# Mixture-of-experts loop: tiles of 256 slots in place of 512, channel chunks in pairs, rings of four

### What does this kernel compute?

```python
def _L0_ffn_ref(x, router_w, w1, w2, w3):
    flat = x.reshape(-1, C)
    probs = jax.nn.softmax(flat @ router_w.T, axis=-1)
    topk_probs, topk_idx = jax.lax.top_k(probs, TOP_K)
    topk_probs = topk_probs / (jnp.sum(topk_probs, axis=-1, keepdims=True) + 1e-09)
    gates = jnp.einsum('nk,nke->ne', topk_probs, one_hot(topk_idx))
    h1 = jnp.einsum('nc,ehc->neh', flat, w1)
    h3 = jnp.einsum('nc,ehc->neh', flat, w3)
    h = jax.nn.silu(h1) * h3
    y = jnp.einsum('neh,ech->nec', h, w2)
    out = jnp.einsum('ne,nec->nc', gates, y)

x = x + conv(layernorm over channels(x))      # a, b, gate, a 64 x 64 product for each channel, output matrix
t = tokens of x
t = t + _L0_ffn_ref(layernorm(t), ...)
```

### What was edited?

- A tile has 256 slots; there are (16384 - 8) // 256 + 8 = 71 of them, in rounds of four with a last round of three. Each tile needs two gathers and two scatters. Rings of weights and rows have four places.
- Two channel chunks of 256 slots lie side by side in one bank, so SiLU and the product are done once for two chunks (three pairs in a tile); each of the three pairs has its own two banks.
- The last chunk has 42 channels. It is computed in two parts of 128 slots that lie on partitions 0 to 63 and 64 to 127; the w2 rows of it are stored on both halves, and the rest of the bank is zero.
- ScalarE copies both halves of the output as they are; a matmul with the matrix "fold" (two identities one above the other) transposes and adds them. VectorE's addition is gone.
- Each tile still copies one whole expert's weights into the ring (640 + 64 columns in place of 640 + 128, and w2).

```diff
-TILE = 512
+TILE = 256
...
-W13 = CH * P + 2 * TP
+W13 = CH * P + TP
 TAIL_AT = CH * P
 HALF = TILE // 2
+PAIRS = NCH // 2
...
-UNROLL = 3
-ROUNDS = NT // UNROLL
+UNROLL = 4
+ROUNDS = -(-NT // UNROLL)
+LAST = NT - (ROUNDS - 1) * UNROLL
...
-        silu_buf = [carve(TILE) for _ in range(2)]
+        silu_buf = [carve(BANK) for _ in range(PAIRS)]
...
-        h_tail = sb("h_tail", [P, TILE])
-        y_both = sb("y_both", [P, 2 * TILE])
-        y_top, y_sum = y_both[:, 0:TILE], y_both[:, TILE:2 * TILE]
+        zeros = sb("zeros", [P, H])
+        fold = sb("fold", [P, C])
+        y_both = sb("y_both", [P, 4 * TILE])
+        y_halves = [y_both[:, i * TILE:(i + 1) * TILE] for i in range(2)]
...
-        h_buf = [h_mem[:, c * TILE:(c + 1) * TILE] for c in range(CH)]
+        h_buf = [h_mem[:, i * BANK:(i + 1) * BANK] for i in range(PAIRS)]
...
+                for at in (0, TP):
+                    ins = a.copy(w2_all[at:at + TAIL, 2 * pr:2 * pr + 2, CH, :],
+                                 src[at:at + TAIL, CH * P:NCH * P].rearrange("p (e c) -> p e c", e=2))
+                ins.then_inc(s_w2ev, 1)
...
-            def silu(r, j, c, first):
-                gi = r * (UNROLL * NCH) + (NCH * j + c)
-                act.wait_ge(m_h, gi + 1)
-                if not (first and NCH * j + c < 2):
-                    act.wait_ge(m_hd, gi - 1)
-                if c < CH:
-                    a.activation(silu_buf[c % 2], ps[:, 2 * (c % 2), :], ACT.Silu).then_inc(m_s, 1)
-                else:
-                    a.activation(silu_buf[c % 2][0:TP, :].rearrange("p (i n) -> p i n", i=2), tail_banks(0, TP, c),
-                                 ACT.Silu).then_inc(m_s, 1)
-
-            def top(r, j, n):
-                act.wait_ge(m_y, r * (UNROLL * NCH) + NCH * j)
-                if n is None or n > 0:
-                    act.wait_ge(m_ys, r * UNROLL + j - 1)
-                a.copy(y_top[0:C, :], ps[0:C, 4, :]).then_inc(m_top, 1)
-
-            def tile(r, j, first, last):
-                for c in range(NCH):
-                    silu(r, j, c, first)
-                    if c == 1 and not (first and j == 0):
-                        top(r, j, j - 1 if first else None)
+            def silu(r, j, p):
+                act.wait_ge(m_h, r * (UNROLL * PAIRS) + (PAIRS * j + p + 1))
+                a.activation(silu_buf[p], ps[:, 2 * p, :], ACT.Silu).then_inc(m_s, 1)
+
+            def y_copy(r, j, first):
+                act.wait_ge(m_y, r * (UNROLL * PAIRS) + PAIRS * j)
+                if not (first and j < 3):
+                    act.wait_ge(m_yt, r * UNROLL + j - 2)
+                a.copy(y_halves[(j - 1) % 2], ps[:, 6, 0:TILE]).then_inc(m_ys, 1)
+
+            def tile(r, j, first):
+                for p in range(PAIRS):
+                    silu(r, j, p)
+                    if p == 0 and not (first and j == 0):
+                        y_copy(r, j, first)
...
+            v.tensor_tensor(fold[:, :], ident[:, 0:C], ident[:, C:P], ALU.add)
...
+            dve.wait_ge(s_w2ev, E // 2)
+            for part in range(2):
+                note(v.memset(ps[part * TP:(part + 1) * TP, 4:6, BANK - (part + 1) * HALF:BANK - part * HALF], 0.0))
...
-                v.tensor_copy(x_tile[j][:, :], ps[:, 5, :]).then_inc(m_xc, 1)
+                v.tensor_copy(x_tile[j][:, :], ps[:, 7, 0:TILE]).then_inc(m_xc, 1)
...
-            def hidden(r, j, c, first):
-                gi = r * (UNROLL * NCH) + (NCH * j + c)
-                dve.wait_ge(m_s, gi + 1)
-                if c == CH:
-                    if not (first and j == 0):
-                        dve.wait_ge(m_y, r * (UNROLL * NCH) + NCH * j)
-                    v.tensor_tensor(h_tail[0:TP, :].rearrange("p (i n) -> p i n", i=2),
-                                    silu_buf[c % 2][0:TP, :].rearrange("p (i n) -> p i n", i=2), tail_banks(TP, 2 * TP, c),
-                                    ALU.mult).then_inc(m_hd, 1)
-                    return
+            def hidden(r, j, p, first):
+                dve.wait_ge(m_s, r * (UNROLL * PAIRS) + (PAIRS * j + p + 1))
                 if not (first and j == 0):
-                    dve.wait_ge(m_y, r * (UNROLL * NCH) + NCH * (j - 1) + c + 1)
-                v.tensor_tensor(h_buf[c], silu_buf[c % 2], ps[:, 2 * (c % 2) + 1, :], ALU.mult).then_inc(m_hd, 1)
-
-            def add_halves(r, j, first):
-                t = r * UNROLL + j
-                dve.wait_ge(m_top, t)
-                if not (first and j == 1):
-                    dve.wait_ge(m_yt, t - 1)
-                v.tensor_tensor(y_sum[0:C, :], y_top[0:C, :], ps[C:P, 4, :], ALU.add).then_inc(m_ys, 1)
+                    dve.wait_ge(m_y, r * (UNROLL * PAIRS) + (PAIRS * (j - 1) + p + 1))
+                v.tensor_tensor(h_buf[p], silu_buf[p], ps[:, 2 * p + 1, :], ALU.mult).then_inc(m_hd, 1)
...
-                                ps[:, 6, 0:NQ * C].rearrange("p (q c) -> p q c", q=NQ),
+                                ps[:, 7, TILE:TILE + NQ * C].rearrange("p (q c) -> p q c", q=NQ),
...
+                for p in range(PAIRS):
+                    if p == 1 and not (first and j == 0):
+                        gated_rows(r, j, first)
+                    if p == 1 and first and j == 0:
                         x_ready(1, 1)
-                    if c == 4 and not (first and j == 0):
-                        gated_rows(r, j, first)
-                if not (last and j + 2 >= UNROLL):
-                    x_ready(r * UNROLL + j + 2, (j + 2) % UNROLL)
-                if not (last and j == UNROLL - 1):
+                    if p == 2 and not (last and j + 2 >= LAST):
+                        x_ready(r * UNROLL + j + 2, (j + 2) % UNROLL)
+                    hidden(r, j, p, first)
+                if not (last and j + 1 >= LAST):
                     gates(r if j + 1 < UNROLL else r + 1, r * UNROLL + j + 1, (j + 1) % UNROLL)
...
+                for j in range(CH):
+                    t_.transpose(w2_bank(pr)[:, j * P:(j + 1) * P], stage_w2[:, j:CH * P:CH], ident[:, :])
+                for at in (0, TP):
+                    ins = t_.matmul(w2_bank(pr)[at:at + TAIL, CH * P:NCH * P], stage_w2[:, CH * P:HID], ident[:, :],
+                                    start=True, stop=True)
                 ins.then_inc(s_w2t, 1)
...
-            def rows_in(r, t, j, first):
+            def rows_in(r, t, j, before_any_y):
                 pe.wait_ge(m_x[j], r * (NQ * 16) + NQ * 16)
-                if not first:
-                    pe.wait_ge(m_xc, t)
+                if not before_any_y:
+                    pe.wait_ge(m_yr, t - 2)
                 for q in range(NQ):
-                    ins = t_.transpose(ps[:, 5, q * P:(q + 1) * P], x_rows[j][:, q, 0:2 * C], ident[:, :])
+                    ins = t_.transpose(ps[:, 7, q * P:(q + 1) * P], x_rows[j][:, q, 0:2 * C], ident[:, :])
                 ins.then_inc(m_xt, 1)
 
-            def hidden(r, j, c, first):
-                gi = r * (UNROLL * NCH) + (NCH * j + c)
-                if c == 0:
-                    t = r * UNROLL + j
-                    pe.wait_ge(m_xc, t + 1)
+            def hidden(r, j, p, first):
+                if p == 0:
+                    pe.wait_ge(m_xc, r * UNROLL + j + 1)
                     pe.wait_ge(m_w[j], r * 32 + 32)
-                if not (first and NCH * j + c < 2):
-                    pe.wait_ge(m_hd, gi - 1)
-                for half in range(2):
-                    k = slice(half * C, (half + 1) * C)
-                    bank = 2 * (c % 2) + half
-                    if c < CH:
-                        ins = t_.matmul(ps[:, bank, :], w13_ring[j][k, c * P:(c + 1) * P], x_tile[j][k, :], start=True, stop=True)
-                    else:
-                        ins = t_.matmul(ps[:, bank, 0:HALF], w13_ring[j][k, TAIL_AT:W13],
-                                        x_tile[j][k, half * HALF:(half + 1) * HALF], start=True, stop=True)
+                if not (first and j == 0):
+                    pe.wait_ge(m_hd, r * (UNROLL * PAIRS) + (PAIRS * (j - 1) + p + 1))
+                for c in (2 * p, 2 * p + 1):
+                    at = c % 2 * TILE
+                    for half in range(2):
+                        k = slice(half * C, (half + 1) * C)
+                        if c < CH:
+                            ins = t_.matmul(ps[:, 2 * p + half, at:at + TILE], w13_ring[j][k, c * P:(c + 1) * P],
+                                            x_tile[j][k, :], start=True, stop=True)
+                        else:
+                            for part in range(2):
+                                ins = t_.matmul(ps[part * TP:(part + 1) * TP, 2 * p + half, at + part * HALF:at + (part + 1) * HALF],
+                                                w13_ring[j][k, TAIL_AT:W13],
+                                                x_tile[j][k, part * HALF:(part + 1) * HALF], start=True, stop=True)
                 ins.then_inc(m_h, 1)
 
-            def y_pair(r, j, c, first):
```

(134 more changed lines are left out.)

6 lines of the change are left out of this document (removed).

### Where does the old version spend its time?

One profiled execution on the slowest core, in us unless ns is written; L12 is line 12 of the kernel. 1 busy time (PEld: TensorE's weight loads), 2 busy tenths in 40 slices (PEclk: granted clock), 3 DMA queues, 4 the chain that ended last, 5 costly groups with the idle time before them and its releaser, 6 DMA issues.

```text
span 622.2 us, 8730 instructions
## 1 busy us (share of the span) xinstructions
PE 496.4 (80%) x2646; PEld 230.0 (37%) x2646; DVE 371.3 (60%) x599; ACT 210.3 (34%) x345; POOL 332.9 (54%) x348
## 2 busy tenths in 40 slices
PE   1489998406973999999898899898899799979804
PEld 1347868303531333333333233333333233323303
DVE  4842377798861666666565566566566565655516
ACT  1753205700000444444344344343434343434301
POOL 7000013700007577777777777777777777777430
PEclk9879896555555999999999999999999999999955
DMA  8520003042025332332423232323233332343048
GB/s 191 117 52 1 25 24 136 22 179 107 0 93 206 77 114 84 111 120 73 122 75 118 76 118 77 118 81 112 77 117 103 91 99 94 106 89 75 13 165 252
DMA packets 39043, 60.82 MB, mean 98 GB/s; under 512 B 20464, under 2 KB 25584, under 8 KB 38640
## 3 DMA queue, kind: packets, MB, share of 16 engines
q1 hardware_dynamic: 28784, 44.45, 21.0%
q0 software_dynamic: 10240, 16.13, 11.3%
HBM read 23.78 MB, written 13.76 MB: 60 GB/s over the span
## 4 chain that ended last, share of the span: by engine, by line
PE 38%; POOL 25%; DVE 14%; issue 12%; DMA 9%; ACT 2%; SPq 0%; POOLq 0%; DVEq 0%; ACTq 0%
POOL loop_mem L421 14%; PE ps L1030 11%; POOL y_rows_of_picks L427 11%; PE ps L1044 6%; PE ps L997 6%; DMA loop_mem<-token_rows,gather_idx 6%; PE ps L929 2%; PE ps L952 2%; PE ps L1015 2%; PE ps L917 1%; PE ps L969 1%; PE ps L918 1%; DMA arena<-x_dram 1%; DMA g_mat<-y_rows_of_picks 1%; DVE x_tile L770 1%
## 5 line engine op out<-in xcount | busy, mean ns | idle before, releaser
L519 ACT ACTIVATE loop_mem<-ps 128x512 f32<-128x512 f32 x195 | 116.5, 597 | 287.0 <-PE ps L1030 287.0
L421 POOL DMA_INDIRECT loop_mem<-token_rows,gather_idx x156 | 150.6, 966 | 113.6 <-DVE scatter_idx L765 63.5
L791 DVE TENSOR_TENSOR a_mat<-loop_mem,ps 128x512 f32<-128x512 f32 x195 | 134.1, 688 | 129.2 <-ACT loop_mem L519 124.9
L1030 PE MATMUL ps<-x_tile,w_ring 64*128 64x512 f32 x780 | 203.8, 624 | 0.9 <-DVE x_tile L770 0.8
L427 POOL DMA_INDIRECT y_rows_of_picks<-loop_mem,scatter_idx x156 | 152.3, 976 | 57.7 <-issue 45.1
L1044 PE MATMUL ps<-a_mat,w_ring 128*64 128x512 f32 x390 | 126.0, 617 | 1.0 <-DVE h_tail L785 1.0
L1030 PEld LDWEIGHTS ps<-x_tile,w_ring 64*128 64x128 f32 x780 | 68.4, 188 | 102.3 <-DVE a_mat L791 50.4
L1015 PE MATMUL ps<-ident,loop_mem 128*128 128x128 f32 x156 | 25.9, 289 | 41.5 <-DMA loop_mem<-token_rows,gather_idx 41.5
L402 POOL TENSOR_TENSOR g_mat<-a_mat,stat 128x1024 f32<-128x1024 f32 x4 | 7.6, 1900 | 85.0 <-DVE stat L634 85.0
L997 PE MATMUL ps<-g_mat,a_mat 128*128 128x156 bf16 x128 | 37.1, 470 | 14.1 <-DVE a_mat L726 14.1
L1044 PEld LDWEIGHTS ps<-a_mat,w_ring 128*64 128x64 f32 x390 | 23.2, 134 | 67.3 <-issue 43.1
(11 more groups left out here) (160 smaller groups left out, 448.2 us busy)
## 6 DMA issues: line engine op xcount, KB each, us to landing
w_ring<-w_all SPq DMA_DIRECT2D x39, 384.0 KB, 2.7
w_ring<-w_all SPq DMA_DIRECT2D x39, 192.0 KB, 3.3
token_rows<-arena SPq DMA_DIRECT2D x1, 4352.0 KB, 11.7
loop_mem<-L_ffn_w_dram SPq DMA_DIRECT2D x16, 160.0 KB
loop_mem<-token_rows,gather_idx POOLq DMA_INDIRECT x156
y_rows_of_picks<-loop_mem,scatter_idx POOLq DMA_INDIRECT x156, 2.2
arena<-x_dram SPq DMA_DIRECT2D x4, 512.0 KB, 8.3
x_rows<-a_mat SPq DMA_DIRECT2D x1, 2048.0 KB, 6.9
```

The source lines that it names most:

```text
L421: g.indirect_dma_start(x_rows[j][:, q, :], None, rows_dram, bass.IndirectOffsetOnAxis(ap=gather_idx[:, t, q:q + 1], axis=0)).then_inc(m_x[ ...
L519: a.activation(silu_buf[c % 2], ps[:, 2 * (c % 2), :], ACT.Silu).then_inc(m_s, 1)
L791: v.tensor_tensor(h_buf[c], silu_buf[c % 2], ps[:, 2 * (c % 2) + 1, :], ALU.mult).then_inc(m_hd, 1)
L1030: ins = t_.matmul(ps[:, bank, :], w13_ring[j][k, c * P:(c + 1) * P], x_tile[j][k, :], start=True, stop=True)
```

### What were the times without the change?

| what | value |
|---|---|
| time, median of 3 | 624.3 us (624.22 to 624.73) |
| the profiled execution's own time | 623.92 us |
| its span | 622.2 us |
| PE busy | 496.4 us (80%) |
| PE weight loads | 230.0 us (37%) |
| DVE busy | 371.3 us (60%) |
| ACT busy | 210.3 us (34%) |
| POOL busy | 332.9 us (54%) |
| mean granted TensorE clock | 0.882 of full speed |

### Faster or slower?

Change in run time: +2.9%.

| | before | after |
|---|---|---|
| time, median | 624.5 us (624.2 to 624.8) | 642.6 us (640.8 to 644.0) |
| ratio to before | | 1.029 (1.026 to 1.032) |
| span of the profiled execution | 622.2 us | 642.2 us |
| PE busy | 496.4 us (80%), 2646 matmuls | 551.5 us (86%), 4199 matmuls |
| PE weight loads | 230.0 us | 324.0 us |

What follows compares the result with a forecast made beforehand. POOL was taken to bound the expert loop, with TensorE next: 624 - 36 - 10 - 1 = 577 us for POOL alone, 593 us for TensorE (369 + 12 = 381 in place of 411). Forecast 588 us, between the two, within 576 to 607.

Steps and rivals of the forecast that it cites:

- POOL sets the end of the kernel before, and TensorE is close behind: Expert loop before the change: POOL's 312 gathers and scatters at 1.27 us, 396 us, and waits fill a stretch of 411 us.
- the waits: POOL waiting for other engines in the expert loop before: 17.6 us, expected to shorten to about 8 us.
- 28 calls fewer, and 577 us with POOL as the only limit: POOL's calls fall to 284, saving 36 us; shorter waits save 10 and the sort 1: 577 us.
- TensorE does a tile of 256 in 5.2 us: TensorE per tile: chunks 2.4, tail 0.45, y products 1.7, row transposes 0.3, fold 0.4 us; 71 x 5.2 = 369 us.
- About 12 us of filling and draining: Expert loop: about 12 us added to TensorE's 369 us, 381 in place of 411.
- the forecast of 593 for TensorE: Whole kernel's time if TensorE limits the expert loop: 381 us in place of 411 gives 593 us.
- VectorE and ScalarE are not the limit: Changed kernel: VectorE and ScalarE have fewer, fuller instructions and do not set the time.
- The way to end slower: a fixed price makes a tile 6.0 us, 637 us: TensorE pays a fixed price for small matmuls and three pairs' waits: 6.0 us a tile, about 637 us; slower 0.05.

### Why was the prediction wrong?

**The cause.** TensorE limits the changed kernel: it works without a pause, 5.84 us a tile, 71 x 5.84 = 415 us. Before, POOL set the pace at 10.2 us for a tile of 512, 39 x 10.2 = 398 us, and TensorE needed 9.19 us. What made TensorE's work grow is a price of about 0.15 us, 0.20 in front of hidden products, each time it goes from weights of one shape to weights of another, whatever the number of columns that follow. It doesn't grow with the columns: from 256 to 512 columns a group of two hidden chunks goes from 1.06 to 1.92 us, which is twice 1.06 less 0.20. A tile has several such changes, and the change to tiles of 256 slots nearly doubles the tiles. In the kernel before, TensorE went through seven groups of a shape in a tile of 512 (hidden products, products with w2, hidden, w2, the sum turned back with the last hidden chunks, row transposes, w2): 39 x 7 = 273. The changed kernel has nine in a tile of 256 (the last chunk in quarters of the array, with weights of 64 x 64, and the fold with its own shape are the added ones): 71 x 9 = 639. At 0.15 us the 366 more are 55 us, and with 0.20 ahead of the hidden groups 60. TensorE's loop grew from 39 x 9.19 = 358 us to 415 us, by 57 us, although the slots fell by 9%: what the switches add is about as large as the whole growth. That leaves about nothing for the rest, the saved slots on one side and the columns and weight loads of the fold on the other; this is by subtraction.

The price was shown in both directions. With two more changes of shape a tile, made by giving two hidden chunks half of their weight columns, so less work, the kernel took 664.3 in place of 642.6 us, and just the two mixed groups grew, from 1.06 to 1.21 us. With the row transposes moved next to the fold (the matmul that turns the output back and adds its two halves), whose weights have the same shape, all work kept, it took 631.9 us, and just the two transposes shrank, from 0.37 to 0.22 us. These runs price two kinds of change. For the others the figure is read from the rows: one hidden chunk takes 0.63 us and two take 1.06, so the second costs 0.43 us and the first carries 0.20 more; a group of products with w2 streams as many columns in as many passes as a hidden chunk and takes 0.58, 0.15 more. The Trainium skill says in TensorEngine Tiling (Array Packing), section Key Properties: "Mode switching requires drain". The trace agrees that such a change costs time, 0.15 us in both runs, for these float32 products at the 2.4 GHz level of the clock.

**Point by point.**

- *POOL sets the end of the kernel before, and TensorE is close behind.* Right. With two of the four gathers of a tile left out it took 594.6 us, and TensorE, never idle, needed 9.19 us a tile where POOL's eight calls had taken 10.2. (The working put 312 calls and the waits at 411 us; 396 + 17.6 are 414. Nothing hangs on the 3 us.)
- *28 calls fewer, and 577 us with POOL as the only limit.* The mechanism is right and the sum a little low. With TensorE's work cut (hidden products on half of the columns, the output turned back from one half), POOL called without a pause, 5.16 us a tile where 5.08 was forecast, which is 6 of the 8 us, and the kernel took 584.8 us.
- *TensorE does a tile of 256 in 5.2 us.* This is the step that failed; it takes 5.84 us. The hidden products were taken as "a quarter of 1.92 us" for each chunk, 2.4 us in all, and are 0.63 + 1.06 + 1.06 = 2.75 us: a group's time was scaled by its columns, when 0.2 us of the 1.92 don't scale. The fold was put at 0.4 and is 0.59, the row transposes at 0.3 and are 0.37. The products with w2 (1.7, measured 1.74) carried "some fixed cost per group" and came out; the last chunk (0.45, measured 0.38) was overrated. The five terms add up to 5.25 and were rounded down to 5.2. 0.64 us a tile are 45 us.
- *About 12 us of filling and draining.* The loop's stretch of 432 us less 415 is 17 us. The first tiles ran at a granted clock of 0.50 to 0.52 up to 205 us, which is part of the 17; why the 12 were too few stays open. With the 45 us the 5 more take the forecast of 593 for TensorE to 643 us, the measured time. The 588 us that was forecast lay between the 593 and the 577 for POOL, and when one of two limits is higher, it is the time, not something between them.
- *VectorE and ScalarE are not the limit.* Right: from 300 to 400 us VectorE is busy for 49 us and ScalarE for 37, and the chain of waits over a tile holds neither.
- *The way to end slower: a fixed price makes a tile 6.0 us, 637 us.* The kernel came near this figure, at 5.84 us a tile and 642.6 us; ending slower had a chance of 5%. The mechanism was half right. It was seen as a price on each small matmul and on waits; the price belongs to the change of shape between groups, and TensorE doesn't wait.

**Which part of the change did it.** With tiles of 256 alone in the old form, one chunk at a time and the halves added by VectorE, the kernel took 630.9 us, 6 us over before. It has seven groups of a shape in a tile, TensorE's pieces are 5.21 us, and waits bring the period to 5.58. The rest of the change took those waits away and added two groups and a dearer way back: 5.84 us and 12 us more. The rows say what was added. The last chunk takes 0.23 us in the old form and 0.38 in quarters of the array, 0.15 us more. The sum turned back and the hidden chunk behind it take 0.20 + 0.55 = 0.75 us in the old form, and the fold and that chunk 0.59 + 0.63 = 1.22, 0.47 us more. Together they are the 0.63 us between 5.21 and 5.84. The fold's part was also measured: with the output turned back by two transposes from one half only (the other half of the sum is left out), which costs TensorE 0.46 us a tile less, the kernel took 608.8 us. The quarters of the array were not tried by themselves.

### What carries over to other kernels?

When a tile is made smaller, split TensorE's time in the trace into what scales with columns and what is paid for each group of products with one weight shape, by comparing a group of one product with a group of two; only the first part shrinks. Put groups with weights of the same shape next to each other, and don't narrow a product to a shape of its own in a tile that is bound by TensorE. When a change relieves one engine, first measure how far behind the next one stands: here it was 1.0 us in 10.2.

### What was unexpected in the hardware?

- Halving the weight columns of two chunks of five made the kernel 3.4% slower (664.3 against 642.6 us), by 0.15 us for each change from 64 x 128 to 64 x 64 weights and back to another shape behind it.
- Between 64 x 128 transposes and 64 x 128 hidden products no such price shows: two transposes and the hidden chunk behind them took 0.20 + 0.55 = 0.75 us together, only 0.12 us more than the 0.63 us of the chunk alone behind products with w2 (128 x 64).
- The fold's four passes with 128 x 128 weights and only 64 columns take 0.59 us, longer than two passes of row transposes with 128 columns (0.37 us with their switch). Its four weight loads alone are busy for 0.52 us:

```profile
404.72 0.52 PEld L1033 LDWEIGHTS ps<-fold,y_both 128*128 128x128 f32 x4 [0.33 <-issue]
404.72 0.66 PE L1033 MATMUL ps<-fold,y_both 128*128 128x64 f32 x4
```
